# Norms with tokens on partitions, a spectrum mixed from PSUM, other orders on TensorE and VectorE, and eight unread products in front of the barrier

### What is the reference?

```python
x = x + bn(pointwise(silu(bn(depthwise5x5(silu(bn(expand(x))))))))  # layer 0, weights routed per image, squeeze-excite
v = groupnorm(x)                                            # layer 1, on v's tokens
xn   = v / max(norm(v), 1e-12)                              # per token, over 96 channels
agg  = softmax(top8(xn @ window(xn))) @ v
enh  = agg + layernorm(v) * ln_w + ln_b
x    = x + enh + ffn(enh)
t    = tokens(x)                                            # layers 2 and 3
X    = fft(relu(bn(layernorm(t) @ w1)))                     # over the 784 tokens
xr, xi = relu(X.re*rd - X.im*id + rb), relu(X.im*rd + X.re*id + ib)
t    = t + bn(ifft(xr + 1j*xi).real @ w2)
t    = t + ffn_fp8(layernorm(t))                            # 96 -> 384 -> 96
q, k, v = split(layernorm(t) @ Wqkv + bqkv)                 # six heads, no softmax
t    = t + ((q @ k.T * scale) @ v) @ Wff + bff
t    = t + ffn_fp8(layernorm(t))
```

### Which lines change?

Each norm turns its tokens onto partitions: TensorE transposes eight tiles of 98 tokens, VectorE takes `bn_stats` and `bn_aggr` of each tile, ScalarE the root of a small tile, VectorE and ScalarE scale four tiles each, TensorE transposes back, and ScalarE or VectorE copies the result out. Layer 1 does the same with seven tiles of 112 tokens, for its length and its layernorm. GpSimd's part in the norms goes. In the linear attention the keys and values are no longer formed: the Gram matrix of the normed tokens is (96 channels and a row of ones), and K and V weights multiply it from either side. The spectrum's cross terms are read by VectorE straight from PSUM. The conv steps, the `rest` steps and the expansions stand in another order on TensorE, ScalarE and VectorE, and TensorE ends each pass with eight products whose result nothing reads. A core of the diff:

```diff
                             m.then_inc(ready["pw"], 1)
-                    def centre(tag, src):
-                        product(PD, cst["centre"][:], src).then_inc(ready[tag + "_centred"], 1)
-                    def variance(tag):
-                        pe.wait_ge(ready[tag + "_squared"], 2)
-                        product(PD, cst["mean"][:], sq2[:]).then_inc(ready[tag + "_var"], 1)
+                    def turn_tokens(p, src, tag):
+                        for t in range(8):
+                            m = pe.transpose(p[0:KT, t // 4, (t % 4) * C:(t % 4 + 1) * C], src[:, t * KT:(t + 1) * KT],
+                                             cst["ident"][0:C, 0:C])
+                        m.then_inc(ready[tag + "_turned"], 1)
+                    def turn_back(p, src, ts, tag):
+                        for t in ts:
+                            m = pe.transpose(p[0:C, t // 4, (t % 4) * KT:(t % 4 + 1) * KT], src[:, t, 0:C],
+                                             cst["ident"][0:KT, 0:KT])
+                        m.then_inc(ready[tag + "_back"], 1)
...
-                    def keys_values(hf):
-                        if hf == 0:
-                            pe.wait_ge(ready["la_normed"], 1)
-                        else:
-                            pe.wait_ge(ready["kvT"], 1)
-                        for j in range(4):
-                            t0 = hf * HALF + j * KT
-                            m = pe.matmul(PD[0:KT, j // 2, (j % 2) * FH:(j % 2 + 1) * FH], xl2[:, t0:t0 + KT],
-                                          cst["w_kv"][:], start=True, stop=True)
-                        m.then_inc(ready["kv"], 1)
...
                             return
                         if k == 0:
-                            centre("ffn0", xh[:])
-                        elif k == 1:
-                            variance("ffn0")
+                            turn_tokens(PD, xh[:], "ffn0")
...
                             contract(0)
                         elif k == 6:
                             pe.wait_ge(ready["ffn0_out"], 1)
-                            centre("la", xw[:])
+                            turn_tokens(PD, xw[:], "la")
                         elif k == 7:
-                            variance("la")
-                        elif k in (8, 9):
-                            keys_values(k - 8)
+                            pe.wait_ge(ready["la_scaled"], 1)
+                            pe.wait_ge(ready["la_scaled_act"], 1)
+                            for t in range(8):
+                                m = pe.matmul(PD[0:C + 1, 0, 0:C + 1], xt2[:, t, :], xt2[:, t, :], start=(t == 0), stop=(t == 7))
+                            m.then_inc(ready["gram"], 1)
+                            turn_back(PD, xt2, range(4, 8), "la")
+                        elif k == 8:
+                            pe.wait_ge(ready["gram_kept"], 1)
+                            turn_back(PD, xt2, range(4), "la")
+                        elif k == 9:
+                            pe.wait_ge(ready["la_normed"], 1)
+                            pe.matmul(PD[0:C + 1, 1, 0:C], gram, cst["w_kv"][:, 0:C], start=True, stop=True)\
+                              .then_inc(ready["gram_k"], 1)
                         elif k == 10:
-                            pe.wait_ge(ready["kvT"], 2)
-                            for t in range(8):
-                                m = pe.matmul(PD[0:C, 0, 0:C], kvT[:, t, C:2 * C], kvT[:, t, 0:C], start=(t == 0), stop=(t == 7))
-                            m.then_inc(ready["kv_sum"], 1)
+                            pe.wait_ge(ready["la_normed"], 2)
+                            pe.wait_ge(ready["gram_k_kept"], 1)
+                            pe.matmul(PD[0:C, 0, 0:C], cst["w_kv"][:, C:2 * C], gram_k, start=True, stop=True)\
+                              .then_inc(ready["kv_sum"], 1)
                         elif k == 11:
                             pe.wait_ge(ready["kv_masked"], 1)
...
                     conv(10)
                     excite(0)
-                    expand((4,))
+                    expand((4, 5))
                     excite(1)
-                    expand((5,))
+                    conv(16)
                     rest(0)
-                    expand((6, 7))
                     project(range(0, 2))
                     conv(20)
-                    expand((8,))
+                    expand((6, 7, 8))
                     if b:
...
                     conv(28)
-                    rest(1)
                     if b:
...
-                        product(PC, cst["ones"][:], sq[:]).then_inc(ready["norm2"], 1)
-                        pe.wait_ge(ready["ln_squared"], 1)
-                        pe.wait_ge(ready["norm2_kept"], 1)
-                        product(PC, cst["mean"][:], ln_t[:]).then_inc(ready["ln_var"], 1)
+                    conv(32)
+                    rest(1)
+                    conv(40)
+                    def turn_rows(src, tag):
+                        for t in range(NT):
+                            m = pe.transpose(PB[0:C, t // 4, (t % 4) * TT:(t % 4 + 1) * TT], src[:, t, :],
+                                             cst["ident"][0:TT, 0:TT])
+                        m.then_inc(ready[tag + "_back"], 1)
+                    if b:
+                        pe.wait_ge(ready["xn_t"], 1)
+                        turn_rows(xn_t, "xn")
                     rest(2)
-                    conv(42)
-                    if b:
-                        pe.wait_ge(ready["xn"], 1)
-                        pe.wait_ge(ready["ln_rstd"], 1)
+                    conv(43)
+                    if b:
+                        pe.wait_ge(ready["xn"], 2)
+                        pe.wait_ge(ready["vT"], 2)
                         for t in range(NT):
+                            if t == 2:
+                                pe.wait_ge(ready["xln_t"], 1)
+                                turn_rows(xln_t, "xln")
                             k0, kn = window(t)
                             if t >= 2:
                                 pe.wait_ge(ready["sim"], t - 1)
...
                     else:
                         rest(3)
...
+                    conv(69)
                     route(1)
+                    rest(6)
                     if b:
                         for n in (0, 1):
                             pe.wait_ge(ready["l1_relu"], n + 1)
                             m = product(PC, cst["l1_w2"][:, n, :], hs[:, n, :], start=(n == 0), stop=(n == 1))
                         m.then_inc(ready["l1_y"], 1)
-                    rest(6)
+                    conv(72)
                     if b:
                         pe.wait_ge(ready["l1_out"], 1)
-                        product(PB, cst["centre"][:], xa[:]).then_inc(ready["fn_centred"], 1)
+                        turn_tokens(PC, xa[:], "fn")
                     rest(7)
-                    if b:
-                        pe.wait_ge(ready["fn_squared"], 1)
-                        product(PC, cst["mean"][:], sq[:]).then_inc(ready["fn_var"], 1)
                     conv(74)
                     rest(8)
...
+                    rest(9)
+                    conv(76)
+                    if b:
+                        pe.wait_ge(ready["fn_scaled"], 1)
+                        pe.wait_ge(ready["fn_scaled_act"], 1)
+                        turn_back(PB, xt, range(8), "fn")
+                    rest(10)
                     if b:
...
+                    conv(80)
+                    rest(12)
                     if b:
                         pe.wait_ge(ready["folded"], 2)
...
-                        rest(11)
-                    rest(12)
-                    conv(86)
+                                m.then_inc(ready["spectrum"], 1)
                     rest(13)
-                    conv(CONV_STEPS)
+                    conv(84)
                     if b:
...
+                    expand((0,))
+                    expand((1,))
+                    rest(15)
+                    expand((2,))
                     rest(16)
-                    expand((2, 3))
+                    expand((3,))
                     rest(17)
                     rest(18)
                     inverse(0)
                     rest(19)
+                    if b and nxt:
+                        for k in range(8):
+                            pe.matmul(PC[0:C, k % 2, 0:HALF], cst["dft"][:, 0, 0:C], cst["dft"][:, 1, 0:HALF], start=True, stop=True)
                 @block.scalar
...
                             A(rwe[:], lg[:], ACT.Exp, bias=lmx[:], accum_out=rws[:]).then_inc(ready["rw_exp"], 1)
-                    def keep_and_square(tag):
-                        act.wait_ge(ready[tag + "_centred"], 1)
-                        A(halves(sq2[:]), pair(PD), ACT.Square).then_inc(ready[tag + "_squared"], 1)
-                        A(halves(cen[:]), pair(PD), ACT.Identity).then_inc(ready[tag + "_squared"], 1)
-                    def rstd(tag, to, src, eps=eps5):
```

(218 more changed lines are left out.)

124 lines of the change are left out of this document (52 added, 72 removed).

### What does the profiler show before the change?

One profiled execution on the slowest core, in us unless ns is written; L12 is line 12 of the kernel. 1 busy time (PEld: TensorE's weight loads), 2 busy tenths in 40 slices (PEclk: granted clock), 3 DMA queues, 4 the chain that ended last, 5 costly groups with the idle time before them and its releaser, 6 DMA issues. The chain is left out here.

```text
span 8893.8 us, 120831 instructions
## 1 busy us (share of the span) xinstructions
PE 7759.5 (87%) x46336; PEld 4716.4 (53%) x46336; DVE 3567.9 (40%) x6949; ACT 3964.5 (45%) x7691; POOL 2961.9 (33%) x2830
## 2 busy tenths in 40 slices
PE   5888898898988988888988989889889888898896
PEld 3555555555555555555555555555555555555553
DVE  2344344443443443443444434434434444344342
ACT  2444444444444444444444444444444444444443
POOL 3333233333333333333333333333333333333330
PEclk9999999999999999999999999999999999999997
DMA  3212222222222222222222221222222222212220
GB/s 84 56 38 56 49 46 55 46 48 57 42 52 54 41 56 51 44 57 45 48 57 46 48 57 38 56 53 41 57 44 49 57 44 49 57 38 56 47 44 5
DMA packets 767137, 437.09 MB, mean 49 GB/s; under 512 B 376129, under 2 KB 754259, under 8 KB 766892
## 3 DMA queue, kind: packets, MB, share of 16 engines
q1 hardware_dynamic: 697458, 380.88, 21.0%
q10 hardware_dynamic: 69632, 55.59, 3.3%
HBM read 25.12 MB, written 19.27 MB: 5 GB/s over the span
## 5 line engine op out<-in xcount | busy, mean ns | idle before, releaser
L1262 POOL TENSOR_TENSOR wmat<-c_diag,kerg 128x320 f32<-128x320 f32 x2304 | 2187.0, 976 | 2207.3 <-PE PA L439 2166.5
L439 PE MATMUL PA<-hR,wmat 128*64 128x196 f32 x23040 | 2399.3, 358 | 398.4 <-PEq L1306 359.9
L439 PEld LDWEIGHTS PA<-hR,wmat 128*64 128x64 f32 x23040 | 1686.7, 147 | 1139.8 <-issue 795.2
L1271 POOL TENSOR_TENSOR xq<-xl,sq 96x784 fp8e5<-96x784 f32 x128 | 246.0, 1922 | 1900.2 <-ACT sq L832 1900.2
L779 ACT ACTIVATE accR<-PA 128x392 f32<-128x392 f32 x576 | 284.2, 493 | 1191.8 <-PE PA L439 1185.7
L622 PE MATMUL PC<-v 96*112 96x308 f32 (+2 forms) x896 | 387.1, 533 | 155.0 <-DVE big L1142 154.1
L798 ACT ACTIVATE accC<-accC,bn 128x784 f32<-128x784 f32 (+1 forms) x320 | 330.4, 1034 | 386.9 <-PEq L1306 203.2
L468 PE MATMUL PA<-xcur,c_exp_w 96*128 96x392 f32 x1024 | 416.7, 520 | 59.7 <-ACT h1p L785 59.6
L499 PE MATMUL PB<-accC,wps 128*96 128x448 f32 (+3 forms) x1280 | 464.8, 504 | 0.0
L837 ACT ACTIVATE room<-PD 128x784 f16<-128x784 f32 x384 | 312.8, 815 | 278.9 <-PE PD L412 278.9
L749 PE MATMUL PB<-c_idft,sq 99*96 99x393 f32 (+1 forms) x1024 | 429.9, 570 | 0.6 <-ACT sq L979 0.6
(11 more groups left out here) (203 smaller groups left out, 12080.2 us busy)
## 6 DMA issues: line engine op xcount, KB each, us to landing
hR<-h1p SPq DMA_DIRECT2D x768, 212.0 KB, 5.3
accC<-accR SPq DMA_DIRECT2D x512, 196.0 KB, 3.4
hR<-h1p ACTq DMA_DIRECT2D x256, 212.0 KB, 5.7
hR<-h1x SPq DMA_DIRECT2D x512, 53.0 KB, 2.0
kerg<-kernp SPq DMA_DIRECT2D x512, 50.0 KB, 2.3
xcur<-in_x SPq DMA_DIRECT2D x64, 294.0 KB, 3.5
out_dram<-xw SPq DMA_DIRECT2D x64, 294.0 KB, 2.6
accC<-accR SPq DMA_DIRECT2D x128, 98.0 KB, 2.6
```

The source lines that it names most:

```text
L439: ins = pe.matmul(PA[64 * t:64 * t + 64, bank("C", q), p % 2 * CW:(p % 2 + 1) * CW], wmat[:, p % WSLOTS, t, dx].rearrange("p c r -> p (c r ...
L1262: m = gp.tensor_tensor(wmat[:, p % WSLOTS, t], cst["diag"][:].unsqueeze(1).unsqueeze(3).to_broadcast([128, K5, GC, ROUT]), taps.unsqueeze( ...
```

### How long did it take before?

| | us |
|---|---|
| median of three runs | 8877.5 |
| profiled execution, its time | 8895.61 |
| its span | 8893.8 |
| TensorE matmuls busy | 7759.5 (87%) |
| ScalarE busy | 3964.5 (45%) |
| VectorE busy | 3567.9 (40%) |
| GpSimd busy | 2961.9 (33%) |
| TensorE idle ahead of the first conv of a pass, after the barrier | 359.9 in all |

### Faster or slower?

The kernel now needs 4.4% more time.

The changed kernel takes 9262.5 us, the median of four runs (9249.6 to 9297.2), against 8870.2 us before: a ratio of 1.0435, 95% interval 1.0394 to 1.0476. That is slower by 392 us, 6.1 us for each of 64 passes, where 8410 us was forecast. The profiled execution has a span of 9247.8 us at a mean granted clock of 0.902 (before 0.929).

What follows compares the result with a forecast made beforehand. TensorE, busy for 87% of the span, was taken to bound the steady pass. Per pass 12 - 4 + 2.3 - 3, about 7.3 us less, times 64 passes 470 us, gave 8410 us, range 8150 to 8700.

Steps and rivals of the forecast that it cites:

- Work taken from TensorE: Steady pass: removed products, keys and values out, 78 transposes in; net about 12 us less TensorE work per pass.
- The eleven removed products: Five centrings, five means and the sum of squares on TensorE: 1.58 us each, 17.4 us for eleven.
- New waits, 3 us: TensorE waiting on VectorE's added small operations and longer norm ping-pongs: 3 us allowed per pass.
- The clock, counted as unchanged: Low clock in mid-pass, 0.54 for 15 us while TensorE waits for similarity tiles: nothing counted as gained.
- this way to the slow side: VectorE's norm chains idle TensorE 8 us more per pass, low clock costs another 5; about 9000 us; slower by over 1%: 0.08.
- Unread products: Eight products at pass end, 6.3 us: push the barrier some 4 us, give back 2.3 us in the first forty conv matmuls.
- The rival that the place of the sum hurts any such kernel: Router's sum moved in the kernel before: its place costs both kernels the same, 8320 to 8400 us; no chance given.

### Why was the prediction wrong?

The forecast was 8410 us (8150 to 8700): 12 us of TensorE work less per pass, 4 us lost and 2.3 us regained by the unread products, 3 us of new waits. The kernel took 9262.5 us against 8870.2 us, a ratio of 1.0435 (1.0394 to 1.0476).

**The main cause.** VectorE sums the next image for the router, and waits for its load, ahead of the first similarity mask, and TensorE waits behind it. The load lands 40.5 us into the pass; VectorE, whose chain ahead of the sum has become shorter, is there at 34.2 us and stands for 6.3 us, TensorE for 4.3 us, with matmuls at half the clock behind. With nothing but that sum moved behind the sixth tile the kernel took 8707 us, 555 us less and 2.1% faster than before (ratio 0.9792, 0.9775 to 0.9808), so this one place is worth more than the whole loss of 392 us. The kernel before stood here too, for 2.4 us; the new norms would have taken that away (0.3 us with the sum moved), and the sum in this place turned it into a longer wait instead.

Two more parts were measured. The mixing of the projection weights stands, 4.2 us long, in front of the Fourier norm's statistics; with only that moved behind the norm the kernel took 8916 us, 347 us less. Without the unread products it took 8980 us, 283 us less. With all three undone, and layer 1's output put between two steps of a norm, it took 8317 us (ratio 0.9354, 0.9339 to 0.9370). Singly they sum to 1185 us and together, with that fourth move, to 946 us; they overlap, most likely in the clock, since a stretch at the low clock can be saved only once. What the fourth move is worth by itself was not tried: TensorE's wait for layer 1's output was its second longest, 2.8 us a pass, and had not been there before.

**Work taken from TensorE: 12 us forecast, 8.6 measured.** Twelve us per pass were forecast from the rows of the removed products and of seven transposes. With the three causes out of the way TensorE was busy for 7105 us instead of 7760, 10.2 us less per pass, but some of that is time won back from the low clock; with matmuls at the low clock counted at half their time it is 8.6 us. The eleven removed products had been priced at 1.58 us each from a row that holds matmuls at both clocks; counted the same way they were worth 1.42 us each, 15.6 us instead of 17.4.

**New waits, 3 us: this is the step that failed.** TensorE's waits other than at the barrier went from 10.2 to 18.3 us per pass, 8.1 us more where 3 were allowed. The allowance was put down without following any chain through VectorE's order; the diff showed the mixing in front of the statistics, and a wait for a load in front of the masks. That the load might come later could be read as well: the expansions of units 6 and 7 were moved behind the projection, so the moves of their rows sit right ahead of the load in the queue (issue to landing 5.6 us, 3.5 before). The DMA page of the Trainium skill ("DMA: Bandwidth & Descriptors", section "Queues, rings and completion order") says that the semaphore increment of such a transfer lands only after every earlier write of the same DMA engine; the trace agrees so far as the longer landing goes, and no run moved the load alone.

**The clock, counted as unchanged: the second half of the same miss.** Time at the lower level went from 1265 to 1808 us, 8.5 us more per pass. TensorE was busy in 986 us of it before and in 1565 after; half of that difference is loss, 4.5 us per pass. The new low stretches stand for the most part behind two waits that the kernel before did not have, 2.8 us for layer 1's output and up to 2.3 us for the Fourier layer's norm: 75 to 100 us into the pass the clock was low for 10.7 us, and for none before. The window behind the first masked tile ran at 0.57 and, once the 4.3 us wait was gone, at 1.00. "TensorE: Matmul & The Clock Gate", section "HAM oscillation — how this bites in real kernels", of the Trainium skill describes a wait for a transfer that drops the clock for the matmuls behind it; the trace agrees. The forecast did name this way to the slow side (8 us more idle, another 5 us by the clock, about 9000 us), with sizes near what was measured (8.1 and 4.5), but gave slower by over 1% a chance of 0.08 only. Its own terms add up to 9050 us rather than 9000, 210 us short; the products cost 2.9 us per pass more than forecast, which is 180 us.

**Unread products: forecast 1.7 us net per pass, 4.6 measured.** In the kernel they were read from they cost about what was forecast: added to the kernel before they cost 88 us, 1.4 us for each of the 62 passes that have them (five runs, 8926.6 to 9011.0 us). TensorE's idle time at the barrier fell from 5.3 to 2.0 us and, in the trace of the fastest of these runs, low-clock time from 1265 to 914 us; the forty conv matmuls behind the barrier took 3.54 us in 41 of 62 passes. In the changed kernel the products cost 283 us, 4.6 us a pass. Most of the difference is the clock: here the forty conv matmuls took 3.54 us in 17 passes only, and TensorE's busy time at the low clock grew by 247 us with the products, where in the kernel before it fell by 162 us.

The rows also show what goes with it. In 30 of the 62 passes TensorE waits 1.8 to 2.0 us for ScalarE just ahead of the products, and in exactly these the products take more than 5.43 us, so a part of them runs at the low clock. With the mixing of weights moved, this wait is left in 2 passes, and the forty conv matmuls took 3.54 us in 59. With the router's sum moved instead it stands in 61 passes, and there each pass lost clock in the products (6.5 to 8.4 us) even where the forty conv matmuls took 3.54 us. No run took this wait away by itself.

**The rival that the place of the sum hurts any such kernel fell.** Moved in the kernel before, it made that slower by 0.5% (1.0029 to 1.0064). Why it costs those 50 us is open; the trace shows only small shifts of TensorE's waits for ScalarE.

### What carries over to other kernels?

When a change takes work off an engine, read for every other engine what stands next in its queue: an engine that comes early to a wait for a load keeps everything behind it waiting, and what used to be covered by the work is then on the path. Put a job that nothing needs soon, such as the mixing of weights for the next pass, behind the chain that the busiest engine waits for, and never in front of its statistics. Price a wait of TensorE with the matmuls behind it at half the clock where the rows show that it falls there, and price the removed work at one clock. Try warming products in the kernel that they are meant for: the same eight cost 1% in one and 3% in the other.

### What did the runs show of the hardware?

Shortening one TensorE wait from 4.3 to 0.3 us per pass, about 256 us in 64 passes, was worth 555 us: the low-clock time fell by 777 us with it. VectorE's three mixing instructions took 1.25 us each beside GpSimd's products and 0.73 us where GpSimd was idle (means of 192); "Perfetto Trace Analysis" of the Trainium skill, section "Optimizing Scalar/DVE Operations", says that GpSimd and VectorE share an SBUF read port, and these two places agree. The Trainium skill's page "TensorE: Matmul & The Clock Gate", section "Part 4: PE-mode transpose", says that transposes do not count as activity for the clock gate in the way matmuls do. No run isolates that; the kernel with all 78 new transposes, without the unread products and with VectorE's three orders changed, had 1054 us at the low clock, less than the 1265 us of before. The transposes themselves follow the granted clock: eight of 98 tokens took 1.51 us in a stretch at the low level and 0.88 us at the full one.
